# Style layers and softplus spread over the first stage, the third up-projection ahead of setup, the context's division behind the split of the maxima

**Trace summary.** The page is one execution under the profiler, slowest core; times in us unless marked ns, Lnnn a source line. Parts: engine busy times, 40 slices in busy tenths (PEclk is TensorE's granted clock), DMA queues, the critical chain, the costliest instruction groups (busy, mean ns, idle before and its releaser), DMA issues.

```text
span 434.6 us, 9524 instructions
## 1 busy us (share of the span) xinstructions
PE 335.2 (77%) x2838; PEld 267.8 (62%) x2838; DVE 225.1 (52%) x1343; ACT 206.3 (47%) x558; POOL 191.6 (44%) x209
## 2 busy tenths in 40 slices
PE   3997387799989989988994989348889809868840
PEld 3564243366657666655991789247789809867840
DVE  5579542777988988813055445982423401111504
ACT  1323743255545455463655756146766505545620
POOL 7022520188887888102102247304346773433430
PEclk9855888899999999999997989759999958999995
DMA  7999900052434484080009601365466426786805
GB/s 256 380 417 411 403 14 2 1 194 108 188 122 171 173 346 140 2 265 2 2 2 304 227 21 53 102 181 167 130 192 181 125 62 200 211 245 199 221 28 145
DMA packets 34365, 71.62 MB, mean 165 GB/s; under 512 B 4235, under 2 KB 20747, under 8 KB 32012
## 3 DMA queue, kind: packets, MB, share of 16 engines
q1 hardware_dynamic: 31820, 65.89, 45.5%
q0 software_dynamic: 2496, 5.13, 3.4%
HBM read 55.59 MB, written 15.42 MB: 163 GB/s over the span
## 4 chain that ended last, share of the span: by engine, by line
PE 37%; DVE 30%; issue 10%; SPq 8%; ACT 7%; DMA 5%; POOL 3%; DVEq 0%; POOLq 0%; ACTq 0%
PE ps L441 33%; DVE biasx L1293 9%; DVE bias L1293 3%; DVE st L1341 2%; DMA k_late<-x_rows 2%; SPq L392 2%; SPq L390 2%; SPq L391 2%; SPq L400 2%; ACT yT L867 1%; ACT v_late L1105 1%; ACT late L867 1%; POOL x_rows L1692 1%; POOL y_home L1713 1%; DVE y_rows L1369 1%
## 5 line engine op out<-in xcount | busy, mean ns | idle before, releaser
L1713 POOL DMA_INDIRECT y_home<-k_late,target x46 | 45.0, 978 | 78.1 <-DVE target L1557 56.1
L1105 ACT ACTIVATE v_late<-ps,k_late 128x128 f32<-128x128 f32 x184 | 52.7, 373 | 23.0 <-PE ps L441 23.0
L1642 POOL TENSOR_TENSOR biasx<-biasx,mneg 128x512 f32<-128x512 f32 x40 | 45.1, 1161 | 30.9 <-ACT mneg L916 30.7
L441 PE MATMUL ps<-q_late,k_late 128*128 128x128 f32 x368 | 51.7, 286 | 5.4 <-ACT q_late L1098 5.4
L1561 DVE TENSOR_TENSOR k_late<-ps,k_late 128x128 f32<-128x128 f32 x46 | 13.4, 291 | 81.9 <-PE ps L441 81.7
L441 PE MATMUL ps<-w_area,v_late 128*128 x368 | 51.0, 283 | 5.7 <-ACT v_late L1105 5.7
L968 ACT ACTIVATE p_area<-ps 128x512 f32<-128x512 f32 x64 | 38.2, 598 | 28.3 <-PE ps L441 27.3
L1293 DVE CUSTOM_DVE_ANT_0 biasx<-ps,biasx 128x128 f32<-128x128 f32 x192 | 42.2, 285 | 18.0 <-PE ps L441 17.5
L441 PEld LDWEIGHTS ps<-q_late,k_late 128*128 128x128 f32 x368 | 47.6, 202 | 5.7 <-ACT q_late L1098 5.7
L441 PEld LDWEIGHTS ps<-w_area,v_late 128*128 128x128 f32 x368 | 46.3, 197 | 7.0 <-issue 6.9
L814 PE MATMUL ps<-packed,k_late 128*128 128x128 f32 x46 | 14.0, 305 | 30.2 <-DMA k_late<-x_rows 30.2
(11 more groups left out here) (230 smaller groups left out, 708.8 us busy)
## 6 DMA issues: line engine op xcount, KB each, us to landing
k_late<-in_exp_pack SPq DMA_DIRECT2D x46, 322.0 KB, 3.1
biasx<-in_attn_bias SPq DMA_DIRECT2D x12, 1024.0 KB, 4.9
x_rows<-tail SPq DMA_DIRECT2D x12, 752.5 KB, 20.7
bias<-in_attn_bias SPq DMA_DIRECT2D x4, 1024.0 KB, 11.8
b_late<-in_l_w SPq DMA_DIRECT2D x8, 512.0 KB, 4.6
biasx<-in_l_w SPq DMA_DIRECT2D x8, 512.0 KB, 7.2
k_late<-x_rows SPq DMA_DIRECT2D x46, 64.5 KB, 2.8
w_area<-in_exp_w SPq DMA_DIRECT2D x1, 2048.0 KB, 10.2
```

What stands on the lines that cost most here:

```text
L441: return pe.matmul(o, l, r, start=start, stop=stop, **kw)
L1105: ins = act.activation(hid[t % 2][:, c, :], bank4(t % 2)[:, c, :], ACT.Relu, bias=packs[t % NW][:, FF + c:FF + c + 1])
L1642: ins = pool.tensor_tensor(part, part, mneg[t % GB][:, :].unsqueeze(1).to_broadcast([S, HQ, S]), ALU.add)
L1713: pool.indirect_dma_start(y_home, bass.IndirectOffsetOnAxis(ap=target[:, t:t + 1], axis=0), y_out[t % NY], None).then_inc(y_sent[t // NT][ ...
```

**Old kernel.**

| what | value |
|---|---|
| median of 3 runs | 434.53 us (429.47 to 434.55) |
| profiled execution | 436.96 us, span in the trace 434.6 us |
| TensorE busy | 335.2 us (77%) |
| VectorE busy | 225.1 us (52%) |
| ScalarE busy | 206.3 us (47%) |
| GpSimd busy | 191.6 us (44%) |
| chain that ended last | PE 37%, DVE 30%, issue 10%, SPq 8%, ACT 7%, DMA 5%, POOL 3% |
| mean granted TensorE clock | 0.893 |

**Computes.**

```python
# L0: x = LN(up(adapter(gelu(down(x)))) + x)
emb = silu(sin_emb(timestep)) @ W_ada + b_ada          # scale, shift
y = LN(x) * (1 + scale) + shift
q, k, v = y @ Wq + bq, y @ Wk + bk, y @ Wv + bv        # 16 heads of 8
scores = where(src_mask, -inf, q @ k.T / sqrt(8) + attention_bias)
ctx = softmax(scores) @ v
x = y + ctx @ Wo + bo
x = x + gelu2((LN(x) * g2 + beta2) @ W1 + b1) @ W2 + b2
# L2: x = LN(gelu(x @ Wi[e] + bi[e]) @ Wo[e] + bo[e] + x)
# L3: the style, one vector per sequence, used late in the program
hyp = relu(se @ hyp_w1 + hyp_b1) @ hyp_w2 + hyp_b2
sty = relu(hyp @ sty_w1 + sty_b1) @ sty_w2 + sty_b2
gamma, beta = split(sty); gamma = softplus(gamma) + 1e-8
h = h_norm * gamma + beta                              # then router, top 2 of 8 experts
```

**Patch.** TensorE issues the third up-projection ahead of the setup products. The four style layers leave the front and stand one each ahead of and behind the keys and queries of groups 0 and 1; ScalarE's activations follow them, and softplus is cut into three: its absolute value with the last style step, its exponential after the modulation of group 2, its logarithm after that of group 3. The first three masks are scaled earlier. The turned rows of all groups go to one PSUM bank instead of two in turn. In the loop, `divide(t - 2)` moves from the middle of the maxima to behind their split, `finish(t - 3)` takes its place, and `project_a`, `project_b` and `project_c` move to later places, the last by a sequence. The normalisations of x2 move one sequence later.

```diff
...
 XW = D + 1
 XROWS = E3 * CAP + 512
 TRASH = NTP * 128
-X2_AT = (6, 10, 14)
+X2_AT = (7, 11, 15)
 POWERS = (("x", 0), ("x", 1), ("x", 2), ("x", 3), ("n", 0), ("l", 0), ("n", 1), ("l", 1), ("t", 0), ("t", 1),
           ("t", 2), ("t", 3))
 NZ = 12
...
         up(1)
         adapt(2)
         down(3)
-
+        up(2)
 
         pe.wait_ge(early_loaded, EARLY)
         for c in range(FC):
...
         for i in range(2):
             ins = mm(ps[:, 0, i * B:(i + 1) * B], w_ada[:, i * D:(i + 1) * D], tmp[:, 7, :])
         ins.then_inc(setup_pe, 1)
-        up(2)
         adapt(3)
-        pe.wait_ge(setup_a, 2)
-        mm(ps[:, 1, 112:128], w_h1[:, :], hyp[0:SE, 0, :]).then_inc(setup_pe, 1)
-        pe.wait_ge(setup_a, 3)
-        mm(ps[:, 1, 128:144], w_h2[:, :], hyp[:, 1, :]).then_inc(setup_pe, 1)
         up(3)
-        pe.wait_ge(setup_a, 4)
-        mm(ps[0:64, 1, 144:160], w_s1[:, :], hyp[:, 2, :]).then_inc(setup_pe, 1)
-        pe.wait_ge(setup_a, 5)
-        mm(ps[:, 1, 160:176], w_s2[:, 0:128], hyp[0:64, 3, :])
-        mm(ps[:, 1, 176:192], w_s2[:, 128:256], hyp[0:64, 3, :]).then_inc(setup_pe, 1)
-        pe.wait_ge(setup_a, 6)
         pe.wait_ge(setup_v, SETUP_ADA)
         pe.wait_ge(weights_loaded, WEIGHTS)
 
+        def style_layer(k):
+            pe.wait_ge(setup_a, 2 + k)
+            if k == 0:
+                ins = mm(ps[:, 1, 112:128], w_h1[:, :], hyp[0:SE, 0, :])
+            if k == 1:
+                ins = mm(ps[:, 1, 128:144], w_h2[:, :], hyp[:, 1, :])
+            if k == 2:
+                ins = mm(ps[0:64, 1, 144:160], w_s1[:, :], hyp[:, 2, :])
+            if k == 3:
+                mm(ps[:, 1, 160:176], w_s2[:, 0:128], hyp[0:64, 3, :])
+                ins = mm(ps[:, 1, 176:192], w_s2[:, 128:256], hyp[0:64, 3, :])
+            ins.then_inc(setup_pe, 1)
 
         def turn_x1(g):
             pe.wait_ge(xn1_ready, g + 1)
-            if g >= 2:
-                pe.wait_ge(yT_ready, g - 1)
-            for j in range(GB):
-                ins = pe.transpose(bank4(g % 2)[:, j, :], xn1[:, g * GB + j, :], ident[:, :])
+            if g:
+                pe.wait_ge(yT_ready, g)
+            for j in range(GB):
+                ins = pe.transpose(bank4(0)[:, j, :], xn1[:, g * GB + j, :], ident[:, :])
             ins.then_inc(yT_psum, 1)
 
         def keys_queries(g):
...
         def attend(t):
 
             turn(t, 0)
+            if t >= 2:
+                project_c(t - 2)
+            turn(t, 1)
+            values(t, 0)
+            turn(t, 2)
             if t:
                 project_a(t - 1)
-            turn(t, 1)
-            values(t, 0)
-            if t:
-                project_b(t - 1)
-            turn(t, 2)
             values(t, 1)
-            if t:
-                project_c(t - 1)
             turn(t, 3)
             if t + 2 < B:
                 scores(t + 2)
             if t + 1 < B:
                 turn_max(t + 1)
             values(t, 2)
+            if t:
+                project_b(t - 1)
             values(t, 3)
 
         for g in range(NG - 1):
             turn_x1(g)
+            if g < 2:
+                style_layer(2 * g)
             keys_queries(g)
+            if g < 2:
+                style_layer(2 * g + 1)
             values_rows(g)
         turn_x1(NG - 1)
         keys_queries(NG - 1)
         pe.wait_ge(memsets, 10)
         pe.wait_ge(vy_read, NG - 1)
+        pe.wait_ge(setup_a, 6)
         pe.wait_ge(qkf_ready, 2 * (NG - 1))
         scores(0)
         values_rows(NG - 1)
...
         first, second = (0, 1), (2, 3)
         pe.wait_ge(mp_ready, B)
         turn_x2(0, (mp_ready, B))
+        project_c(B - 2)
         turn_x2(1, (mp_ready, B))
         ff_hidden(0, first)
         project_a(B - 1)
...
             act.wait_ge(exp_psum, g + 1)
             act.activation(eT[0:A0, g * GT:(g + 1) * GT], ps[0:A0, 4 + g % 2, :], ACT.Copy).then_inc(eT_ready, 1)
 
+        def scale_mask(t, j):
+
+            act.activation(mneg[j][:, :], mask[:, t, :], ACT.Copy,
+                           scale=MASKED).then_inc(mneg_ready, 1)
+
+        def early_masks():
+            act.wait_ge(mask_loaded, 16)
+            scale_mask(0, 0)
+            scale_mask(1, 1)
+            scale_mask(2, 2)
+
         down_gelu(0)
         down_gelu(1)
         adapted(0)
...
         down_gelu(2)
         adapted(2)
         down_gelu(3)
+        early_masks()
         act.wait_ge(setup_pe, 2)
         act.activation(hyp[0:SE, 0, :], ps[0:SE, 1, 96:112], ACT.Copy).then_inc(setup_a, 1)
         adapted(3)
-        act.wait_ge(setup_pe, 4)
-        act.activation(hyp[:, 1, :], ps[:, 1, 112:128], ACT.Relu, bias=col(C_HB1)).then_inc(setup_a, 1)
-        act.wait_ge(setup_pe, 5)
-        affine(hyp[:, 2, :], ps[:, 1, 128:144], 1.0, col(C_HB2)).then_inc(setup_a, 1)
-        act.wait_ge(setup_pe, 6)
-        act.activation(hyp[0:64, 3, :], ps[0:64, 1, 144:160], ACT.Relu, bias=col(C_SB1, 64)).then_inc(setup_a, 1)
-        act.wait_ge(setup_pe, 7)
-        affine(sty[:, 2, :], ps[:, 1, 160:176], 1.0, col(C_SG)).then_inc(l_act, 1)
-        affine(sty[:, 1, :], ps[:, 1, 176:192], 1.0, col(C_SB)).then_inc(setup_a, 1)
-
-        def soft_plus():
-            act.wait_ge(l_act, 2)
-            act.activation(sty[:, 3, :], sty[:, 2, :], ACT.Abs).then_inc(l_act, 1)
+        def style_step(k):
+            act.wait_ge(setup_pe, 4 + k)
+            if k == 0:
+                act.activation(hyp[:, 1, :], ps[:, 1, 112:128], ACT.Relu, bias=col(C_HB1)).then_inc(setup_a, 1)
+            if k == 1:
+                affine(hyp[:, 2, :], ps[:, 1, 128:144], 1.0, col(C_HB2)).then_inc(setup_a, 1)
+            if k == 2:
+                act.activation(hyp[0:64, 3, :], ps[0:64, 1, 144:160], ACT.Relu, bias=col(C_SB1, 64)).then_inc(setup_a, 1)
+            if k == 3:
+                affine(sty[:, 2, :], ps[:, 1, 160:176], 1.0, col(C_SG)).then_inc(l_act, 1)
+                affine(sty[:, 1, :], ps[:, 1, 176:192], 1.0, col(C_SB)).then_inc(setup_a, 1)
+                act.wait_ge(l_act, 2)
+                act.activation(sty[:, 3, :], sty[:, 2, :], ACT.Abs).then_inc(l_act, 1)
+
+        def plus_exp():
             act.wait_ge(l_act, 3)
             act.activation(sty[:, 3, :], sty[:, 3, :], ACT.Exp, scale=-1.0).then_inc(l_act, 1)
+
+        def plus_log():
             act.wait_ge(l_act, 4)
             act.activation(sty[:, 3, :], sty[:, 3, :], ACT.Ln, bias=1.0).then_inc(l_act, 1)
-            act.preload_act_table(ACT.Exp)
-
-        def scale_mask(t, j):
-
-            act.activation(mneg[j][:, :], mask[:, t, :], ACT.Copy,
-                           scale=MASKED).then_inc(mneg_ready, 1)
-
-        act.wait_ge(mask_loaded, 16)
-        scale_mask(0, 0)
-        scale_mask(1, 1)
-        scale_mask(2, 2)
 
         def modulate(g):
 
...
                 act.wait_ge(vy_psum, g - 1)
             for j in range(GB):
                 b = g * GB + j
-                ins = affine(yT[g % 2][:, j, :], bank4(g % 2)[:, j, :], ada[:, 0, b:b + 1], ada[:, 1, b:b + 1])
+                ins = affine(yT[g % 2][:, j, :], bank4(0)[:, j, :], ada[:, 0, b:b + 1], ada[:, 1, b:b + 1])
             ins.then_inc(yT_ready, 1)
 
         act.wait_ge(setup_v, SETUP_ADA)
         for g in range(NG):
             modulate(g)
+            if g < 2:
+                style_step(2 * g)
+            if g == 2:
+                plus_exp()
+            if g == 3:
+                plus_log()
             for which, cb, sc in ((0, C_BK, 1.0), (1, C_BQ, DH ** -0.5)):
                 act.wait_ge(qk_psum, 2 * g + which + 1)
                 if which == 0 and g >= 2:
                     act.wait_ge(qm_ready, g - 1)
                 o = qkf[g % 2][:, :] if which == 0 else q_cols[:, g * GT:(g + 1) * GT]
                 affine(o, ps[:, 2 + which, :], sc, col(cb)).then_inc(qkf_ready, 1)
+            if g < 2:
+                style_step(2 * g + 1)
+            if g == 3:
+                act.preload_act_table(ACT.Exp)
             act.wait_ge(vy_psum, g + 1)
             b0 = 4 + 2 * (g % 2)
             vy = ps[:, b0:b0 + 2, :].rearrange("p n (j c) -> p (n j) c", j=2)
             act.activation(v_rows[:, g * GB:(g + 1) * GB, :], vy[:, :, 0:D], ACT.Copy)
             act.activation(y_rows[:, g * GB:(g + 1) * GB, :], vy[:, :, D:2 * D], ACT.Copy).then_inc(vy_read, 1)
-            if g == 0:
-                soft_plus()
 
         def context_out(t):
             act.wait_ge(pv_done, NQ * (t + 1))
...
                     act.wait_ge(scores_ready, t)
                 scale_mask(t + 3, (t + 3) % GB)
             exponent(t, 1)
-            if t:
-                context_turned(t - 1)
             exponent(t, 2)
             exponent(t, 3)
             if t + 1 < B:
                 max_turned(t + 1)
+            if t:
+                context_turned(t - 1)
 
 
         def x2_turned(n):
...
         add_input(0)
         add_input(1)
         norm_l0(0)
+        add_input(2)
         adaptive()
-        add_input(2)
         norm_l1(0)
```

(8 more changed lines are left out.)

**Effect.** The edit saved 2.8% of the run time.

The changed kernel takes 422.50 us (median of four runs, 418.93 to 423.68) against 434.54 us before (median of four). The ratio is 0.9724, 95% interval 0.9661 to 0.9786, which is 9.3 to 14.7 us of 434.5. The profiled execution after took 422.75 us, its span is 420.3 us.

A forecast was written before the change was run, and what follows sets the result against it. ScalarE was taken to stand on the first stage's path and VectorE's maxima to gate the attention loop's scores. 434.5 less 5 less 4 gave 425.5 us; the prediction was 425.0, range 419.0 to 430.5.

The forecast's parts named there:

- its direct price, 4.5 us: First stage: TensorE idles while softplus and its table loads delay modulating group 1, 47.1 to 51.57 us; removal saves 4.5 us.
- the first stage's net: First stage: style layers out of the front and softplus out of the gap, less what moved pieces cost; net 5 us.
- 1.7 given back: Groups 0 to 3: relocated style-layer work and two table loads, mostly in ScalarE's waits for TensorE, cost 1.7 us.
- The style layers' 2.2 us: Front of the first stage: removing the style layers saves about 2.2 us between 34.75 and 36.99 us.
- The table loads: First stage: two loads moved into groups 0 to 3; feared to land in front of the keys' eviction.
- The loop: Attention loop: moving the division behind the maxima's split saves 0.3 us a sequence, over some 14 sequences about 4 us.
- The second normalisation, one sequence later: Its third group, delayed by one sequence, is covered by the last sequence's work.
- The rivals: Strongest not-faster way: the final addition eats the loop's gain, table loads precede the keys' eviction; about 431 us, no separate chance.
- the addition's wait: Attention loop: the final addition, moved into the maxima, waits for a later projection; feared to eat the loop's whole gain.
- The sum: Whole kernel: 434.5 less 5 for the first stage less 4 for the attention loop is 425.5 us.

**Why the prediction came out as it did.**

**The main cause.** ScalarE did softplus in one piece, with three table loads, ahead of the modulation of group 1 that TensorE waited for. Put back in one piece into the changed kernel, it cost 6.6 us of the way from the first turn (TensorE's first transposition of the normalised rows) to the first addition of the maxima (the start of VectorE's work in the attention loop), and the kernel took 429.2 us instead of 422.5, in another set of runs in which the kernel before took 434.4 us instead of 434.5. Moved by itself into later waits of ScalarE, with everything else as before, it took the kernel from 435.1 to 426.4 us (ratio 0.9787, 0.971 to 0.9864), and the same way became 7.9 us shorter; 0.8 us of these lie ahead of softplus's old place and are not its doing. The prediction named this wait and its direct price, 4.5 us; the run with it put back showed 4.48, and behind it 2.1 us more from matmuls at 1.2 GHz.

**The step that was mis-sized** is the first stage's net, put at 5 us: 2.2 for the style layers, 4.5 for softplus, less 1.7 given back by the pieces in their new places. Between the profiles it was 11.6 us: the first turn came 3.1 us earlier, the way behind it was 8.5 us shorter.

- The style layers' 2.2 us counted the time between the last up-projection's end (34.75; the prediction calls it the third, it is that of the fourth group) and the first turn (36.99). The turn does now stand right behind it, but that up-projection itself also starts 0.77 us earlier (31.91 for 32.68), with two style layers of 0.6 us gone ahead of it and a wait of 0.68 us for ScalarE new there. No run moved the style layers without the third up-projection, so the 3.1 us are those of the two together; in executions with slower matmuls of the adapter ahead they are the same (39.96 and 39.99 us against 36.88 to 36.95).
- Left out was TensorE's clock. Five groups of matmuls that ran wholly or partly at 1.2 GHz before ran at 2.4 GHz after: the keys of group 1 (3.78 to 1.98 us, granted clock 0.50 to 1.00), the values of groups 0 and 1 (2.63 to 1.98, 2.78 to 1.99), the keys of group 3 (3.43 to 1.98) and the first scores (1.34 to 1.14), 4.9 us in all. With the 4.5 of softplus that makes 9.4; the measured 8.5 leaves about 0.9 given back, where 1.7 was forecast. The style layers show as 0.3 to 0.4 us ahead of the keys of group 1 (11.1 to 11.2 us behind the first turn, 10.8 in the run that moved softplus alone) and as 0.7 us between the keys of groups 1 and 2 (7.0 us with them, 6.3 without).
- The table loads cost the path nothing. In group 2 the load and the exponential take 1.5 us in a place where ScalarE had waited 1.22 us for TensorE, so the keys' copy came 1.39 us behind the start of the keys instead of 1.16; but from the keys of group 2 to those of group 3 it stayed 6.28 us.
- How much of the clock's 4.9 us is softplus's is settled only in part. In three profiles TensorE had idled 6.6 to 6.7 us ahead of a group's keys (the kernel before, the kernel with the loop's part alone, the changed kernel with softplus put back), of group 1 in the first two and of group 2 in the third: these keys took 3.78 us at a granted clock of 0.50. In the profiles with 1.9 to 2.1 us of idle time there the same keys took 1.98 to 1.99 us, save for one run. The Trainium skill, "TensorE: Matmul & The Clock Gate", Part 1, has the engine throttled by default and released by activity. These rows agree. But in that run, with the gap of the kernel before filled by spare matmuls (1.96 us idle), the keys still took 2.70 us (granted clock 0.72) and the next group's 3.66 (0.51), and with softplus moved alone the keys of group 3 took 3.67 us (0.52). The keys of group 0 took 3.41 to 3.78 us in every profile, with no more than 1.7 us of idle time ahead of them. Why the clock was low there stays open.

**The loop** was forecast at 4 us and measured 2.6 in the changed kernel, 2.5 in the kernel before with the loop's part of the change alone. The prediction said that TensorE's wait for the division would go, and that the final addition, put into the maxima, would wait for a projection that comes after the next sequence's first turn. Both are in the trace: the transpose no longer waits, the addition waits 0.30 us. The size was off: 0.3 us a sequence was forecast, a plain sequence went from 6.65 to 6.50 us. The division's 0.76 us left the maxima, but with the wait of 0.30 us came the addition itself, 0.21 us until the next maximum starts (104.04 to 104.25); it had stood behind the split before, where VectorE waited for scores anyway. Taking 0.39 us of TensorE's work out of each sequence left the period at 6.48 us, so it is not TensorE's whole list that sets it. The trace shows a circle over two engines: TensorE goes from the scores through the next turn to the projection, 3.4 us; 0.2 us pass until VectorE has it; then the addition, the second half of the maxima and their split take VectorE 2.9 us, and the next scores start. The old circle, with the division's 0.76 us in it, was only 0.15 us longer.

**The second normalisation, one sequence later,** was forecast as covered. The first residual addition behind the attention came 0.66 us later after the last split (22.39 instead of 21.73 us), by the third nothing was left of it.

**The rivals and the total.** That the addition's wait would eat the loop's whole gain did not happen: 2.5 us remained. The table loads did land ahead of the keys' copies, as the prediction feared, but at no cost to the path. The sum gave 425.5 us, the forecast said 425.0, and 422.5 was measured. That it came so near is in part luck: of the span, the first stage was put too low by 6.6 us and the loop too high by 1.4, which partly cancel, and of the 14.3 us by which the profiled spans differ the medians show 12.0, as the profiled execution of the kernel before took 436.96 us and its median is 434.5.

A table load costs ScalarE here 1.28 us and the next activation starts within 0.03 us of its end, so a switch is about 1.3 us (a load at 53.66 us, its activation at 54.95, in the changed kernel with softplus put back whole). The Trainium skill, "ScalarE: Activation LUTs", section "What ACT_TABLE_LOAD costs", gives about 1283 ns for the load and a drain of about 1380 ns besides. The load agrees, the drain does not show: softplus's three loads with two activations between them took 4.35 us there (53.66 to 58.01), which three times 1.28 us and twice 0.22 us all but fill, and the measurement decides.

**To carry to other kernels.**

A small piece of side work on an in-order engine costs what the main line waits behind it: 4.5 us of table loads for 16 columns cost the full 4.5 us ahead of a modulation and nothing on the path when cut up and placed where that engine waits for matmuls anyway. When a stage is shortened, read how long the same matmuls take at either clock: here that was 4.9 us, as much as the wait itself. When a step is moved out of a circle of engines, follow the new circle through what took its place: the loop gained 0.15 us a sequence of the 0.76 us moved, and a busy share near 98% did not mean that all of TensorE's work set the pace.

**What was not expected of the hardware.**

The same adapter matmuls, at the same place in the program, took the time of either clock from one execution to the next (1.93 or 3.62 us). TensorE's timeline, the kernel before and then the kernel with the first stage's part of the change alone:

```profile
14.15 1.93 PE L441 MATMUL ps<-w1e,wsel 33*32 33x128 f32 x16
```

```profile
14.12 3.62 PE L441 MATMUL ps<-w1e,wsel 33*32 33x128 f32 x16
```

With the adapter matmuls around them that shifts everything behind by some 3 us: kernels with the old front made their first turn at 36.99, 39.06, 39.96 and 39.99 us, those with the new one at 33.91, 36.88, 36.89 and 36.95 us. Comparing absolute times of two profiles could have been wrong by 3 us; distances from the first turn do not hold this shift.

The granted clock in the records can differ from what the durations show. In the kernel before with TensorE's gap filled by spare matmuls, the windows view (busy time of PE, PEld, DVE, ACT and POOL, clock, DMA share, GB/s) and TensorE's timeline of the same stretch:

```profile
42.70:48.50 5.80, 5.77 (x17) 3.51 (x18) 5.66 (x24) 1.70 (x3) 1.17 (x1) 1.00 1.02 413
```

```profile
42.73 3.68 PE L441 MATMUL ps<-yT,weights 128*128 128x512 f32 x4 [1.66 <-ACT yT L870]
```

A granted clock of 1.00 stands beside keys that took 3.68 us, where the same shape takes 1.98 us at 2.4 GHz; so the clocks above are read from the durations, and the granted clock is given where the two agree. The Trainium skill, "TensorE: Matmul & The Clock Gate", "Seeing it yourself", warns that the clock gate's trace events have been seen to be unreliable. This row agrees.
